# First image's conv1: half of the products of six chunks made during the load of x

**Profiler page.** The page is one execution under the profiler, slowest core; times in us unless marked ns, Lnnn a source line. Parts: engine busy times, 40 slices in busy tenths (PEclk is TensorE's granted clock), DMA queues, the critical chain, the costliest instruction groups (busy, mean ns, idle before and its releaser), DMA issues.

```text
span 868.1 us, 6403 instructions; the slowest of 8 cores (855.9 to 868.1 us)
## 1 busy us (share of the span) xinstructions
PE 738.1 (85%) x1734; PEld 322.8 (37%) x1734; DVE 673.6 (78%) x959; ACT 542.9 (63%) x634; POOL 410.8 (47%) x194
## 2 busy tenths in 40 slices
PE   0019999999999999999959599999999999999900
PEld 0004444444444444444424244444444444444400
DVE  4774897846999999899983255545999999899994
ACT  0001333226999997899943155428999997799873
POOL 0000000005999997797700000006999996888600
PEclk9999999999999999999988799999999999999955
DMA  8992875207978785049999966629999976059998
GB/s 261 315 332 90 223 215 172 69 0 190 258 239 244 241 244 183 0 144 257 297 269 280 242 230 223 234 99 228 260 241 244 241 192 193 2 172 288 300 332 311
DMA packets 134388, 185.64 MB, mean 214 GB/s; under 512 B 5392, under 2 KB 101200, under 8 KB 134352
## 3 DMA queue, kind: packets, MB, share of 16 engines
q1 hardware_dynamic: 130448, 176.18, 70.8%
q10 hardware_dynamic: 3904, 9.06, 2.8%
HBM read 118.11 MB, written 67.11 MB: 213 GB/s over the span
## 4 chain that ended last, share of the span: by engine, by line
PE 68%; DVE 9%; DMA 8%; SPq 4%; ACT 4%; issue 3%; POOL 2%; DVEq 0%; ACTq 0%; POOLq 0%
PE ps_conv L614 23%; PE ps_dw L634 20%; PE ps_dw L576 15%; PE ps_conv L576 6%; SPq L442 4%; DMA out<-fin_ring 3%; DMA body<-in_x 3%; DVE ps_dw L1104 3%; PE ps_dw L551 2%; DMA x_ring<-in_x 1%; ACT ps_conv L872 1%; DVE ps_dw L1088 1%; POOL x_ring L511 1%; ACT stat_ring L818 1%; PE ps_conv L705 1%
## 5 line engine op out<-in xcount | busy, mean ns | idle before, releaser
L634 PE MATMUL ps_dw<-body,diag 128*128 128x512 f32 x616 | 272.0, 594 | 1.0 <-DVE body L1098 1.0
L614 PE MATMUL ps_conv<-body,w_s 128*128 128x512 f32 x496 | 220.3, 595 | 0.0
L818 ACT ACTIVATE stat_ring<-body,taps 128x1024 f32<-128x1024 f32 x143 | 158.7, 1136 | 25.3 <-DVE body L1053 13.3
L634 PEld LDWEIGHTS ps_dw<-body,diag 128*128 128x128 f32 x616 | 115.2, 189 | 146.9 <-issue 144.9
L511 POOL TENSOR_TENSOR fin_ring<-fin_ring,stat_ring 128x1024 f32<-128x1024 f32 x66 | 156.0, 2369 | 24.9 <-ACT stat_ring L818 19.5
L1104 DVE SCALAR_TENSOR_TENSOR ps_dw<-body,taps,ps_dw 128x1024 f32<-128x1024 f32 x124 | 159.9, 1290 | 4.4
L614 PEld LDWEIGHTS ps_conv<-body,w_s 128*128 128x128 f32 x496 | 91.8, 188 | 121.6 <-issue 105.5
L1274 DVE BATCH_NORM_STATS2 h_stats<-body 128x6 f32<-128x512 f32 x112 | 70.3, 683 | 56.4 <-ACT body L892 56.3
L892 ACT ACTIVATE body<-ps_dw,bias 128x1024 f32<-128x1024 f32 x44 | 48.4, 1115 | 103.8 <-PE ps_dw L576 103.8
L1053 DVE SCALAR_TENSOR_TENSOR body<-ps_conv,neg_beta,x_ring 128x1024 f32<-128x1024 f32 x62 | 77.2, 1282 | 33.8 <-PE ps_conv L614 33.8
L511 POOL TENSOR_TENSOR stat_ring<-stat_ring 128x1024 f32<-128x1024 f32 x36 | 85.1, 2367 | 14.3 <-ACT stat_ring L818 11.7
(11 more groups left out here) (170 smaller groups left out, 804.7 us busy)
## 6 DMA issues: line engine op xcount, KB each, us to landing
x_ring<-in_x SPq DMA_DIRECT2D x40, 1024.0 KB, 9.2
x_dram<-body SPq DMA_DIRECT2D x64, 512.0 KB, 5.6
stat_ring<-in_x SPq DMA_DIRECT2D x24, 1024.0 KB, 6.8
out<-fin_ring SPq DMA_DIRECT2D x36, 512.0 KB, 8.6
fin_ring<-x_dram SPq DMA_DIRECT2D x33, 512.0 KB, 6.9
body<-in_x SPq DMA_DIRECT2D x15, 1024.0 KB, 25.6
body<-x_dram SPq DMA_DIRECT2D x29, 512.0 KB, 8.6
out<-fin_ring ACTq DMA_DIRECT2D x16, 512.0 KB, 6.1
```

The costliest lines, as they stand in the source:

```text
L614: mm = pe.matmul(ps[:, n * BANK:(n + 1) * BANK], w2_s[:, i, o * P:(o + 1) * P], rows(i, k * ROWS + 1 + n * BROWS, BROWS), start=i == 0, st ...
L634: mm = pe.matmul(ps[:, n * BANK:(n + 1) * BANK], diag[:, o, m], rows(o, k * ROWS + 1 + dy + n * BROWS, BROWS, 1 + dx), start=m == 0, stop= ...
L818: nc.scalar.activation(grid(tap_part(o, k) if m == 0 else product_buffers[product_buffer[n]]), rows(o, k * ROWS + 1 + dy, ROWS, 1 + dx), A ...
```

**Old kernel.**

| | us |
|---|---|
| median of 2 runs (871.28 to 871.30) | 871.29 |
| the profiled execution's own time | 869.93 |
| its span in the profile, slowest core (all cores 855.9 to 868.1) | 868.1 |
| busy: TensorE / VectorE / ScalarE / GpSimd | 738.1 / 673.6 / 542.9 / 410.8 |
| TensorE busy between 0 and 60 us | 0 |
| TensorE busy between 100 and 180 us | 80.0 |
| VectorE busy between 100 and 110, 140 and 150, 170 and 180 us | 10.0, 6.35, 5.18 |
| GpSimd busy between 72.1 and 180 us | 0 |

**Reference program.**

```python
def layer0(x, w1, b1, w2, b2):           # x: 16 x 256 x 128 x 128, f32
    h = relu(conv1x1(instance_norm(x), w1, b1))
    return relu(conv1x1(instance_norm(h), w2, b2))

def layer1(x, a1, a2, refine_w, refine_b):
    p = mean(x, (2, 3))
    a = sigmoid(leaky_relu(p @ a1.T, 0.01) @ a2.T)
    y = depthwise_conv3x3(x * a[:, :, None, None], refine_w) + refine_b
    return leaky_relu((y - mean(y)) * rsqrt(var(y) + 1e-5), 0.01)

def _gn(v, G=32, eps=1e-5):              # mean and variance over 8 channels and all pixels
    ...
x = x + layer0(_gn(x), ...)
x = x + layer1(_gn(x), ...)
```

**Modification.** x of image 0 is loaded by halves: all of half 0 in eight transfers of two chunks, then half 1. Half 0's statistics and its weights `w1_s[:, 0]` are made while half 1 loads. With them TensorE makes half 0's products of chunks 3, 5, 7 and 9, which ScalarE copies to `fin_ring` and `x_ring` (`carry`), and then seven of the eight banks of chunks 0 and 1, which stay in PSUM (`prepare`). In conv1, these products are skipped. For the four carried chunks ScalarE writes half 1's product and the bias without cutting at zero, GpSimd adds the carried part, and ScalarE cuts at zero in a second pass (`cut_carried`), one chunk later. The loads of x for conv2's first two chunks move behind those of `stat_ring`, the filler products ahead of conv1 go, and the constants' loads are issued by ScalarE after its copies.

```diff
+        PREPARED = [(k, o, n) for k in range(2) for o in range(HALVES) for n in range(2)][:-1]
+        CARRIED = [3, 5, 7, 9]
+        def carried(k, o):
+            c = CARRIED.index(k)
+            return (fin_ring if c < 2 else x_ring)[:, c % 2, o]
+        def carried_slot(k):
+            return (ps_conv, ps_dw)[CARRIED.index(k) % 2]
...
-            for k in range(K - 1):
-                sp.dma_start(first_x[:, :, k * CP:(k + 1) * CP], dram_chunk(xv, 0, k)
-                             ).then_inc(first_x_loaded[k], 16)
-            sp.dma_start(first_x[:, 0, NPIX - CP:], xv[:, 0, NPIX - CP:]).then_inc(first_x_loaded[K - 1], 16)
+            for o in range(HALVES):
+                for j in range(K // 2):
+                    end = 2 * j + (1 if (o, j) == (HALVES - 1, K // 2 - 1) else 2)
+                    sp.dma_start(first_x[:, o, 2 * j * CP:end * CP], xv[:, o, 2 * j * CP:end * CP]
+                                 ).then_inc(first_x_loaded[o * K // 2 + j], 16)
             sp.dma_start(first_x[:, 1, NPIX - CP:], xv[:, 1, NPIX - CP:]).then_inc(last_x_loaded, 16)
+            for k in range(K):
+                load_stat(1, k)
+
+            sp.wait_ge(carried_added, carried_half(CARRIED[-1], 1))
             for k in range(2):
                 load_x_conv2(0, k)
-            for k in range(K):
-                load_stat(1, k)
...
+            for o in range(HALVES):
+                first_group_rsqrt(o)
+                first_rsqrt(o)
+            for k in CARRIED:
+                for o in range(HALVES):
+                    h = rows(o, k * ROWS + 1, ROWS)
+                    pool.wait_ge(carried_kept, carried_half(k, o))
+                    pool.wait_ge(h_written, half(0, k, o))
+                    nc.gpsimd.tensor_tensor(h, h, grid(carried(k, o)), ALU.add).then_inc(carried_added, 1)
...
-                        for i in range(HALVES):
+                        there = b == 0 and ((k, o, n) in PREPARED or k in CARRIED)
+                        for i in range(1 if there else 0, HALVES):
...
-                                           start=i == 0, stop=i == HALVES - 1)
+                                           start=i == 0 or (b == 0 and k in CARRIED), stop=i == HALVES - 1)
...
+            def carry(k):
+                for o in range(HALVES):
+                    if k in CARRIED[2:]:
+                        pe.wait_ge(carried_kept, carried_half(k, o) - 2 * HALVES)
+                    for n in range(2):
+                        at = k * CP + n * BANK
+                        mm = pe.matmul(carried_slot(k)[:, o, n * BANK:(n + 1) * BANK],
+                                       w1_s[:, 0, o * P:(o + 1) * P], first_x[:, 0, at:at + BANK],
+                                       start=True, stop=True)
+                    mm.then_inc(carried_made, 1)
+            def prepare(banks):
+                for k, o, n in banks:
+                    at = k * CP + n * BANK
+                    pe.matmul((ps_dw if k else ps_conv)[:, o, n * BANK:(n + 1) * BANK],
+                              w1_s[:, 0, o * P:(o + 1) * P], first_x[:, 0, at:at + BANK],
+                              start=True, stop=False)
...
             pe.wait_ge(first_weights_loaded, 16 * 2)
+            first_mean(0)
+            first_square(0)
+            pe.wait_ge(first_chain, first_after(0, "w"))
+            for k in CARRIED:
+                carry(k)
             pe.wait_ge(first_x_loaded[K - 1], 16)
-            keep_busy(3)
-            x_mean(0)
-            keep_busy(1)
-            x_square(0)
-            keep_busy(3)
+            pe.wait_ge(carried_kept, carried_half(CARRIED[-1], 1))
+            prepare(PREPARED[0:3])
+            first_mean(1)
+            prepare(PREPARED[3:4])
+            first_square(1)
+            prepare(PREPARED[4:])
...
+            for k in CARRIED:
+                for o in range(HALVES):
+                    act.wait_ge(carried_made, carried_half(k, o))
+                    nc.scalar.activation(carried(k, o), carried_slot(k)[:, o], ACT.Copy).then_inc(carried_kept, 1)
 
             act.wait_ge(first_x_loaded[K - 2], 16)
...
+                function = ACT.Identity if b == 0 and k in CARRIED else ACT.Relu
...
+            def cut_carried(k, o):
+                act.wait_ge(carried_added, carried_half(k, o))
+                h = rows(o, k * ROWS + 1, ROWS)
+                nc.scalar.activation(h, h, ACT.Relu).then_inc(carried_written, 1)
...
+                if k - 1 in CARRIED:
+                    for o in range(HALVES):
+                        cut_carried(k - 1, o)
...
+                    if b == 0 and k in CARRIED:
+                        dve.wait_ge(carried_written, carried_half(k, o))
+                    else:
+                        dve.wait_ge(h_written, half(b, k, o))
...
+            for j in range(K // 2):
+                count_first_x(0, j)
+            dve.wait_ge(x_counted, K // 2)
+            first_steps_early(0)
+            first_steps_to_mean(0)
+            for j in range(K // 2):
+                if j == K // 2 - 1:
+                    dve.wait_ge(x_counted, K - 1)
+                    first_steps_early(1)
+                count_first_x(1, j)
+                if j == 0:
+                    first_steps_to_te(0)
+                if j == 1:
+                    dve.wait_ge(first_weights_loaded, 16 * 2)
+                    first_steps_to_weights(0)
             dve.wait_ge(x_counted, K)
+            first_steps_to_mean(1)
+            first_steps_to_te(1)
+            first_steps_to_weights(1)
```

More of the change, by code:

```diff
@@ L194, in conv_preact_kernel @@
         x_chain = sem("x_chain")
+        first_chain = sem("first_chain")
+        first_bias = sem("first_bias")
+        carried_made = sem("carried_made")
+        carried_kept = sem("carried_kept")
+        carried_added = sem("carried_added")
+        carried_written = sem("carried_written")
         a_chain = sem("a_chain")
@@ L204, in conv_preact_kernel @@
         G_STEPS = ["total", "mean", "high", "prod", "dev", "low", "high2", "lowhigh", "q", "prod2", "ve", "rstd"]
+        FIRST_STEPS = ["early", "earlysum", "aggr", "prod", "dev", "dev2", "q", "prod2", "ve", "grstd",
+                       "t", "t2", "te", "rstd", "s", "w"]
         X_STEPS = ["early0", "early1", "earlysum", "aggr0", "aggr1", "prod", "dev", "dev2", "q", "prod2",
@@ L221, in after, with x_after, first_after, carried_half @@
             return n * len(steps) + steps.index(name) + 1
+        def x_after(b, name):
+            return after(X_STEPS, b - 1, name)
+        def first_after(o, name):
+            return after(FIRST_STEPS, o, name)
+        PREPARED = [(k, o, n) for k in range(2) for o in range(HALVES) for n in range(2)][:-1]
[3 more added lines that the diff above has]
+            return (fin_ring if c < 2 else x_ring)[:, c % 2, o]
+        def carried_half(k, o):
+            return CARRIED.index(k) * HALVES + o + 1
+        def carried_slot(k):
+            return (ps_conv, ps_dw)[CARRIED.index(k) % 2]
         def division(o, k):
@@ L487, in x_group_rsqrt, with first_group_rsqrt, first_rsqrt @@
             def x_group_rsqrt(n):
-                pool.wait_ge(x_chain, after(X_STEPS, n, "ve"))
+                pool.wait_ge(x_chain, x_after(n, "ve"))
                 power(x_grstd[:], x_q[:], 2).then_inc(x_chain, 1)
             def x_rsqrt(n):
-                pool.wait_ge(x_chain, after(X_STEPS, n, "te"))
+                pool.wait_ge(x_chain, x_after(n, "te"))
                 power(xr[:], xs_[:], 2).then_inc(x_chain, 1)
+            def first_group_rsqrt(o):
+                pool.wait_ge(first_chain, first_after(o, "ve"))
+                power(x_grstd[:, o:o + 1], x_q[:, o:o + 1], 1).then_inc(first_chain, 1)
+            def first_rsqrt(o):
+                pool.wait_ge(first_chain, first_after(o, "te"))
+                power(xr[:, o:o + 1], xs_[:, o:o + 1], 1).then_inc(first_chain, 1)
             def u_rsqrt(b, o):
@@ L526, in conv2_phase @@
                 u_rsqrt(b, 1)
-            x_group_rsqrt(0)
-            x_rsqrt(0)
+            for o in range(HALVES):
[7 more added lines that the diff above has]
+                    nc.gpsimd.tensor_tensor(h, h, grid(carried(k, o)), ALU.add).then_inc(carried_added, 1)
             pool.wait_ge(conv1_done, half(0, K - 1, 1))
@@ L579, in conv1_chunk @@
                                            conv1_x(k)[:, i, n * BANK:(n + 1) * BANK],
-                                           start=i == 0, stop=i == HALVES - 1)
+                                           start=i == 0 or (b == 0 and k in CARRIED), stop=i == HALVES - 1)
                     mm.then_inc(conv1_done, 1)
             def conv1_phase(b):
-                pe.wait_ge(x_chain, after(X_STEPS, b, "w1"))
+                if b == 0:
+                    pe.wait_ge(first_chain, first_after(1, "w"))
+                else:
+                    pe.wait_ge(x_chain, x_after(b, "w1"))
                 for k in range(K):
@@ L588, in conv1_phase @@
```

(89 more changed lines are left out.)

**Effect.** Run time went down by 2.5%.

| | before | after |
|---|---|---|
| median, us (same chips) | 870.68 | 848.83 |
| ratio, 95% interval | | 0.9746 (0.9723 to 0.9768) |
| the profiled execution's own time / its span | 869.93 / 868.1 | 847.67 / 845.9 |
| busy: TensorE / VectorE / ScalarE / GpSimd | 738.1 / 673.6 / 542.9 / 410.8 | 738.7 / 673.9 / 558.3 / 428.8 |
| mean over the 8 cores, us: last statistics of x begin | 66.7 | 59.8 |

The change makes the kernel faster by 2.5%. Both kernels were profiled and timed once more, on another chip: 872.61 before, 849.68 after, a ratio of 0.9743 (0.9705 to 0.9780). Any program on all 8 cores has, in some of its executions, a slower state, in which the cores of one die take longer at a lower clock; the ratios and intervals here leave those executions out, and where every execution of a comparison was of that kind, the kernel before included, none is given.

What follows compares the result with a forecast made beforehand. The prediction took TensorE to bound image 0's conv1, after the load of x. It summed 871.3 - 19.8 (products) - 1 (shorter chain, less filler) + 1 (VectorE's lag) and wrote 850.5 us, range 847 to 857.

Steps and rivals of the forecast that it cites:

- 23 x 0.86 = 19.8 us: In image 0's conv1, bounded by TensorE: 23 of 128 products leave its path at 0.86 us each, saving 19.8 us.
- VectorE waiting for the h of each chunk: In image 0's conv1: TensorE is never idle, 6.87 us per chunk, and VectorE sits waiting for each chunk's h.
- The moved products fit, just in time, under 1 us lost.: During image 0's load: last carried copy near 64 us, prepared products end at 66.6, last statistics at 66.1; under 1 us lost.
- About 1 us from one aggregation and one scaling fewer and less filler.: In the chain: one aggregation and one scaling fewer, and less filler, give about 1 us more.
- I allow 1 us for VectorE's lag.: In conv1: VectorE, 4.75 us per chunk, lags a chunk or two, catches up in the last six; 1 us allowed.
- Nothing after conv1 changes, so all of it should reach the end.: After image 0's conv1: nothing changes, so the whole gain should reach the kernel's end, 850.5 us.
- 871.3 - 19.8 - 1 + 1: Whole kernel: time before, less 19.8 for products, less 1 for chain and filler, plus 1 for VectorE's lag; given as 850.5.

**Why the prediction was right, and where it was off.**

**The main cause: 23 of conv1's 128 products left TensorE's path.** The prediction said that TensorE bounds conv1 of the first image without a gap, so that each product made during the load of x, when TensorE has nothing to do, is 0.86 us less: 23 x 0.86 = 19.8 us. It holds. From conv1's start to complete statistics of h the mean core took 113.5 us before and 93.8 after, 19.7 less; a carried chunk takes 3.43 us where a whole one takes 6.87. With the 23 products still made early but not used, the kernel took 915.3 us against 914.7 for the kernel before beside it, and with the same products used (and two filler products in conv2) 893.8: 21.5 us hang on their use, under a lowered clock. The ratios to the kernel before are 1.0011 (0.9970 to 1.0052) and 0.9774 (0.9691 to 0.9857). Of those 21.5 us, the traces show 20.3 by the time that the statistics of h are complete.

One reason that the prediction gave for this was only half right: it had VectorE waiting for the h of each chunk. In the kernel before it waits only from 129.8 us on (1.40, then 2.02 us a chunk); before that it is itself behind. TensorE never waits for it, so the sum wasn't touched.

**"The moved products fit, just in time, under 1 us lost."** The load has no term in the sum, and it should have had one. The prediction took x's statistics to end at 66.1 us as before. They ended at 61.2 on the slowest core and, core by core, 4.5 to 9.9 us earlier than before, 6.9 on the mean. Most of that is from rows of 8 KB instead of 4: in the kernel before, such rows alone brought the mean to 61.9 from 66.7, on another chip; the load by halves without any early products had 59.0 on that same chip. The carried products ended a little earlier than said too (last copy at 61.3 instead of 64). But the load ended earlier still, so it is they that now set the start: the last copy, and the three prepared products that follow it, stand ahead of the group mean, and VectorE waits 3.17 us for it (3.6 on the mean core, 0.6 before). With only two chunks carried, that wait was gone and conv1 began at 64.3 us instead of 67.5.

"DMA: Bandwidth & Descriptors" in the Trainium skill ("Why small descriptors are slow (HBM only)") puts a fixed overhead of about 3 cycles on each packet of a DMA engine. An estimate from that page's figures (3 cycles added to 128 beats of 32 bytes, or to 256) gives 0.7 us in 60 for 8 KB rows over 4 KB ones, far less than the 4 to 5 us that these traces show; the measurement decides.

**"About 1 us from one aggregation and one scaling fewer and less filler."** That is about what the shorter chain gave. But it was all that the sum had for the start, and conv1 starts 5.0 us earlier on the mean core (72.5 to 67.5), 4.0 on the slowest (72.1 to 68.1): on the mean 6.9 from the load, less 3.0 for the longer wait, and 1.1 from the chain.

**"I allow 1 us for VectorE's lag."** It cost nothing: conv1's start to complete statistics is shorter by 19.7 us, all that the products can give. VectorE needs 4.75 us per chunk, fell behind while the short chunks ran, and was back just in time: it waited 0.17 us for the last chunk but one, and on four cores not at all. GpSimd's additions (2.2 us each here) did not slow its counts (2.45 us for four beside them, 2.46 before), and ScalarE never made TensorE wait.

**"Nothing after conv1 changes, so all of it should reach the end."** This held nearly on the mean core and missed on the slowest. At complete statistics of h the mean core is 24.8 us ahead, and its span is 24.2 shorter; in the second pair of traces, on another chip, it is 25.2 and 24.2. The slowest core's span is only 22.2 shorter: it stands 7.3 us above the mean now, 5.3 before. One piece is visible, a loss of clock in conv2. There TensorE is idle for 1.93 us in both kernels, and on most cores its granted clock then falls to 0.50 (1.2 GHz), for 1.7 or 3.4 us. It costs the mean core 2.1 us in the changed kernel and 1.1 in the kernel before, and the slowest core 3.4 and nothing. With two filler products there, and 0.23 us idle, it fell on no core. Why the cores spread more in the end isn't shown: the later waits differ too (on the slowest core, one store of the output holds its chain for 21.11 us at 429 us, where it held it for 26.01 at 450).

**The near match is in part luck.** The terms as written, 871.3 - 19.8 - 1 + 1, make 851.5 and not 850.5. The measured 848.8 came close because two things that the sum did not have are of opposite sign: conv1 started some 4 us earlier than it said, and 2 to 3 us of the gain do not reach the end of the slowest core.

How much of the earlier start reaches the end: at full clock, of the mean core's 24.2 us at most 19.7 can be the products, so at least 4.5 us of the 5.0 (of 5.5 in the second pair) are the start. On the slowest core it isn't shown apart. The kernels that had the start without the savings ran only where the clock was lowered; conv1 began some 3 us earlier there than in the first trace of the kernel before, and they gave 0 and 6 us.

**What to carry to other kernels.**

Where an engine is idle during a load and bounds the stage behind it, half-finished products of the input that is already there can be made ahead and added later by an engine with slack; the gain is their count times their time, as long as the last of them do not stand ahead of a small operation that the start waits for. Here they do: by the traces, two of the four carried chunks gave 6.9 us and cost 3. A group mean issued ahead of the three prepared products was not tried. And when a change reorders a load, ask what becomes of its rows: rows of 8 KB instead of 4 moved the end of this load by 4 to 5 us, more than any term of the sum but one.

**What the hardware showed that was not expected.**

- 16.8 MB in rows of 8 KB instead of 4 KB were loaded and counted 4 to 5 us earlier (on different chips), at a busy share of the DMA engines near 1.0 in both.
- On three of the chips used, some 8 to 12 us after the first early product and with no gap between them, the granted clock fell from 1.00 to 0.81 while the load still ran, wherever four chunks were carried (0.81 lies between the levels of 1.2 and 2.4 GHz, 0.50 and 1.00); in the first trace of the changed kernel it stayed at 1.00 through the same products. Work made early is paid at that pace.
- After 1.93 us idle, eight single-column products took 1.75 us on one core and 1.05 on the same core of the kernel before, and the chunk behind them 9.79 and 7.14. The same gap brings the clock down on some cores and not on others: on seven of eight in the changed kernel, five of eight in the kernel before, six of eight with the products unused. With the gap filled to 0.23 us it fell on none.
